# Reordering the opening of a ViT tower on TensorE: two fills of x ahead of the table, weights and x by turns

**Profile.** One profiled execution on the slowest core, in us unless ns is written; L12 is line 12 of the kernel. 1 busy time (PEld: TensorE's weight loads), 2 busy tenths in 40 slices (PEclk: granted clock), 3 DMA queues, 4 the chain that ended last, 5 costly groups with the idle time before them and its releaser, 6 DMA issues.

```text
span 351.1 us, 8416 instructions
## 1 busy us (share of the span) xinstructions
PE 315.8 (90%) x3349; PEld 239.6 (68%) x3353; DVE 276.5 (79%) x621; ACT 221.3 (63%) x405; POOL 75.5 (21%) x129
## 2 busy tenths in 40 slices
PE   6998999997998899998997899989988999989866
PEld 1777668886775577885875678867755778746535
DVE  4426545988799799786999799786998897867975
ACT  1451357676968784649778775569588946645932
POOL 1062100143041060033221330130410600360031
PEclk9899999999999999999999999999999999999989
DMA  8980047500000322900001315600003220000002
GB/s 169 263 256 0 1 125 137 103 2 2 0 2 2 99 59 72 199 9 0 0 2 62 83 54 116 121 3 2 0 1 101 57 68 7 2 4 0 0 0 71
DMA packets 46994, 19.78 MB, mean 56 GB/s; under 512 B 38339, under 2 KB 46187, under 8 KB 46955
## 3 DMA queue, kind: packets, MB, share of 16 engines
q1 hardware_dynamic: 46758, 19.07, 23.0%
q10 hardware_dynamic: 196, 0.17, 0.2%
HBM read 14.23 MB, written 5.00 MB: 55 GB/s over the span
## 4 chain that ended last, share of the span: by engine, by line
PE 47%; DVE 33%; ACT 10%; issue 7%; POOL 2%; DVEq 0%; POOLq 0%; ACTq 0%
PE ps L732 11%; PE ps L894 7%; PE ps L837 6%; DVE region L1337 5%; PE ps L919 4%; DVE acc L1305 4%; DVE amax L1314 4%; DVE hs L1289 4%; PE ps L812 4%; DVE acc L1297 3%; PE ps L791 3%; ACT patT L562 2%; POOL small L481 2%; ACT xn L631 2%; DVE st L1161 2%
## 5 line engine op out<-in xcount | busy, mean ns | idle before, releaser
L791 PE MATMUL ps<-wpT,patT 128*128 128x256 f32 (+1 forms) x240 | 55.1, 381 | 0.4 <-ACT patT L568 0.4
L791 PEld LDWEIGHTS ps<-wpT,patT 128*128 128x128 f32 (+1 forms) x240 | 43.0, 182 | 8.4 <-ACT patT L568 0.6
L812 PE MATMUL ps<-xlnT,wqkv 128*128 128x296 f32 x128 | 36.3, 421 | 2.6 <-ACT kb L603 2.6
L616 ACT ACTIVATE pT<-ps 111x606 f32<-111x606 f32 x32 | 21.6, 675 | 26.5 <-PE ps L732 26.5
L1195 DVE TENSOR_REDUCE mxb<-ps 101x16 f32<-101x592 f32 x32 | 24.5, 765 | 12.1 <-PE ps L837 12.1
L1289 DVE TENSOR_TENSOR hs<-ps,rbc 128x592 f32<-128x592 f32 x32 | 24.0, 764 | 11.8 <-PE ps L957 10.9
L485 POOL TENSOR_TENSOR small<-small 128x1 f32<-128x1 f32 x20 | 11.3, 565 | 92.3 <-DVE small L1242 92.3
L812 PEld LDWEIGHTS ps<-xlnT,wqkv 128*128 128x128 f32 x128 | 22.7, 190 | 12.1 <-ACT kb L603 3.9
L837 PE MATMUL ps<-kb,qT 32*64 32x74 f32 (+1 forms) x1024 | 29.0, 233 | 2.1 <-ACT qT L598 0.5
L894 PE MATMUL ps<-vblk_room,pT 111*37 111x51 f32 (+3 forms) x768 | 27.9, 216 | 0.9 <-ACT pT L616 0.9
L654 ACT ACTIVATE acc<-hs,cb,cw 128x592 f32<-128x592 f32 x28 | 23.7, 884 | 7.8 <-DVE hs L1289 5.6
(11 more groups left out here) (128 smaller groups left out, 647.8 us busy)
## 6 DMA issues: line engine op xcount, KB each, us to landing
xr<-in_x_dram SPq DMA_DIRECT2D x18, 288.0 KB, 5.5
region<-in_L_ffn_w_dram SPq DMA_DIRECT2D x2, 1024.0 KB, 15.9
out_dram<-h SPq DMA_DIRECT2D x16, 128.0 KB, 1.8
vscr<-v SPq DMA_DIRECT2D x4, 408.0 KB, 2.6
vblk_room<-vscr SPq DMA_DIRECT2D x12, 127.5 KB
vblk_room<-in_x_dram SPq DMA_DIRECT2D x2, 540.0 KB, 7.1
vblk_room<-vscr SPq DMA_DIRECT2D x12, 76.5 KB
q<-in_L_tok_W_proj_dram SPq DMA_DIRECT2D x1, 768.0 KB, 10.1
```

The costliest lines, as they stand in the source:

```text
L791: ins = pe.matmul(ring_at(g, "patch", t)[0:r, 0:E], patT[:, c, t * P:t * P + r], wpT[:, c, :], start=(c == 0), stop=(c == PC - 1))
L812: ins = pe.matmul(ring_at(g, "qk", i)[:, 0:HALF], wqkv[:, k, m * P:(m + 1) * P], xlnT[:, k, n * HALF:(n + 1) * HALF], start=(k == 0), stop ...
```

**Old kernel.**

| | before |
| --- | --- |
| time, median of 3 runs | 354.37 us (354.09 to 355.31) |
| the profiled execution's own time | 352.92 us |
| its span in the trace | 351.1 us |
| busy TensorE, VectorE, ScalarE, GpSimd | 90%, 79%, 63%, 21% |
| chain that ended last, by engine | TensorE 47%, VectorE 33%, ScalarE 10%, issue 7% |

**Computes.**

```python
def reference(x, cls_tok, W_proj, b_proj, pos_emb, W_qkv, b_qkv, W_out, b_out, w1, conv_w, conv_b, w2):
    patches = patchify(x, 16)                                  # (64, 36, 768)
    h = einsum('bnd,ed->bne', patches, W_proj) + b_proj + pos_emb
    h = concatenate([broadcast(cls_tok), h], axis=1)           # (64, 37, 256)
    h = h + attn(layernorm(h), W_qkv, b_qkv, W_out, b_out)     # 16 heads of 16
    h = h + ffn(layernorm(h), w1, conv_w, conv_b, w2)          # act_quant, ternary weights, 3-tap conv, silu
    return h
```

**Change tried.** On TensorE, pixels.0 and pixels.1 go ahead of the table; warm.0 leaves the list, and `WARM` goes from 12 to 15. After the table, the fills of x and of the weights alternate (pixels.2, wpt.0, pixels.3, wpt.1, pixels.4, wpt.2, pixels.5). The first patch tile follows at once, and the second part of x stands in two threes, one ahead of patch.1 and one ahead of patch.2; warm.1 and warm.2 stay inside them. `WIDE_FILLS` follows that order, so that some fills have another bank. ScalarE copies pixels.0 and .1 ahead of unfold.1; VectorE copies the three parts of the table, then the three of the weights, and does unfold.2 after all six. `LATER_WIDE`, the order of the later groups, comes out as it was.

```diff
-WARM = 12
+WARM = 15
...
-WIDE_FILLS = [("pixels", f) for f in range(PC + 2)] + [
-    ("patch", 0), ("pixels", PC + 2), ("pixels", PC + 3), ("patch", 1), ("pixels", PC + 4), ("pixels", PC + 5),
+WIDE_FILLS = [("pixels", f) for f in range(PC)] + [("patch", 0)] + [("pixels", f) for f in range(PC, PC + 3)] + [
+    ("patch", 1)] + [("pixels", f) for f in range(PC + 3, XFILLS)] + [
     ("turn1", 0), ("patch", 2), ("turn1", 1), ("vals", 0), ("patch", 3), ("turn1", 2),
...
         SCALAR_FIRST = """
-            unfold.1 pixels.0 pixels.1 pixels.2 pixels.3 pixels.4 pixels.5 unfold.3 pixels.6 pixels.7 pixels.8
+            pixels.0 pixels.1 unfold.1 pixels.2 pixels.3 pixels.4 pixels.5 unfold.3 pixels.6 pixels.7 pixels.8
...
         TENSOR_FIRST = """
-            table.0 table.1 warm.0 table.2 wpt.0 wpt.1 pixels.0 wpt.2 pixels.1 pixels.2 pixels.3 pixels.4 pixels.5
-            pixels.6 pixels.7 patch.0 pixels.8 warm.1 pixels.9 patch.1 pixels.10 warm.2 pixels.11 patch.2 turn1.0
+            pixels.0 pixels.1 table.0 table.1 table.2 pixels.2 wpt.0 pixels.3 wpt.1 pixels.4 wpt.2 pixels.5
+            patch.0 pixels.6 pixels.7 warm.1 pixels.8 patch.1 pixels.9 pixels.10 warm.2 pixels.11 patch.2 turn1.0
...
         VECTOR_FIRST = """
-            unfold.0 table.0 wpt.0 table.1 wpt.1 table.2 unfold.2 wpt.2 embed.0 stats1.0 embed.1 mean1.0 stats1.1
+            unfold.0 table.0 table.1 table.2 wpt.0 wpt.1 wpt.2 unfold.2 embed.0 stats1.0 embed.1 mean1.0 stats1.1
```

**Estimate beforehand.** The prediction took the opening to be bound by TensorE: 1.0 (fills) + 0.85 (warm.0) + 1.1 (clock) - 0.8 (waits), about 2.1 us, so 354.4 becomes 352.3 us, range 351.0 to 353.7.

**Effect.** New time over old: 0.9919, so faster.

| | before | changed |
| --- | --- | --- |
| time, median of 11 runs | 354.37 us (352.21 to 355.31) | 351.28 us (350.37 to 360.40) |
| ratio to before | | 0.9919, 95% interval 0.9895 to 0.9942 |
| the profiled execution's own time | 352.92 us | 351.23 us |
| its span | 351.1 us | 349.4 us |

The changed kernel is 0.8% faster, about 2.9 us by the ratio. Two of the eleven executions of the changed kernel, at 359.84 and 360.40 us with a mean clock of 0.962, count as slow and are left out of the ratio; over all eleven its mean is 352.81 us, against 353.85 before. The two traces differ by only 1.7 us, so something differs between executions as well.

The account below looks back on a forecast made before the run.

Parts of the forecast that it names:

- The clock, forecast at 1.1 us: Opening, table: with TensorE kept busy, its eight instructions take 1.86 us at full clock instead of 2.98; about 1.1 us back.
- The moved fills: Opening, ahead of the table: two fills of x, 0.51 us each, move into TensorE's idle time; 1.0 us saved.
- the dropped warm-up pair: Opening, TensorE: warm.0 is dropped and leaves the path; 0.85 us saved.
- the new waits: Opening: pixels.2 waits for VectorE's table copy, about 0.3 us, patch.0 for pixels.5's copy, 0.47; 0.8 us added.
- The gain reaches the end: After the opening: patch tiles, first norm and attention hang on this chain, so the 2.1 us reach the end nearly whole.
- The strongest way to the other side: Opening: table and weights stay longer at half clock, TensorE waits for later unfolds; 355.6 us, slower by over 0.3% 0.05.
- The waits for the later unfold.1 and unfold.2: Opening, part of the slower case: ScalarE's unfold.1 and VectorE's unfold.2 leave TensorE waiting ahead of pixels.3 and pixels.6; no separate size.

**Why the prediction was right, and its sum was not.**

The time (351.28 us, forecast 352.3 with a range of 351.0 to 353.7) and the direction were right. The sum behind them was not: the clock gave more than forecast and the new order less, and the two errors partly cancel. That the time lies within the range is to that extent luck.

The main cause of the measured gain is TensorE's clock in the opening. In the trace of the change it stays at the 2.4 GHz level from the table to the patch tiles; in both traces of the kernel before it falls to the 1.2 GHz level there. In the one that is nearer to the usual execution (354.56 us, mean granted clock 0.981) the second patch tile starts at 24.44 us, against 21.60 in the changed kernel: 2.84 us of the 3.4 by which the spans differ. The other 0.6 us lie behind the opening, in that trace mostly in the tail, where the clock was low for longer as well.

That this is the clock and not the order is shown by the span at equal clock. Among executions with a mean clock of 0.995 the changed kernel takes 349.4 us (median of 7), and the old order with three more warm-up products, or with the idle time filled by 25, takes 349.45 and 349.5 (4 and 1). So the old order is as fast as the new one within about 0.1 us in the executions in which the clock holds, and from 0.995 to 0.981 the spans of the old order go from there to about 353. What differs is how often the clock holds. Of the eleven executions of the change seven reach 0.995 and two 0.990, but two lie at 0.962, at 359.84 and 360.40 us. Of 58 executions of the kernel before none reaches 0.995, 29 lie at 0.981 and none lower.

Point by point:

- **The clock, forecast at 1.1 us: mis-sized.** In the first trace of the kernel before, the table and the warm-up pair inside it take 2.98 + 0.85 + 0.68 = 4.51 us. With 25 warm-up products in place of 12 and nothing else changed, which fills the idle time, the clock was up there, and the same instructions in the same order take 1.73 + 0.53 + 0.43 = 2.69. The low stretch cost 1.82 us there, and the second patch tile started 1.77 us sooner after the change. A second trace of the same program before, a more usual execution at 354.56 us, lost another 1.07 us to the clock ahead of the first patch tile. This is why the times differ by 2.9 us and the first two traces by 1.7: the first trace of the kernel before happened to be one of its better executions (352.92 us, median 354.37). The working from the lines was right for the table's eight instructions; the prediction took one execution's clock for the kernel's.
- **The moved fills (1.0 us), the dropped warm-up pair (0.85) and the new waits (0.8), forecast at 1.05 us together: wrong.** This is the step that failed. From the table's start to the second patch tile the changed kernel takes 11.99 us. The old order with the idle time filled by 25 products takes 13.70, of which 1.64 is the low clock in its first patch tile (4.43 us instead of 2.79); the 12.06 that remain are an estimate of the old order at full clock. So the new order is worth about 0.1 us, or up to 0.4, since the first eight table instructions took 1.73 us in that trace, right behind the products, and 2.01 in the changed kernel. Putting the two fills behind the table again, with the rest of the change kept, cost 0.3 us only, and the warm-up pair is 0.53 us at full clock. The two waits were forecast rightly in kind and at 0.8 us together measure 0.96: 0.35 for VectorE's copy of the table and 0.61 for ScalarE's copy of pixels.5 in front of the first patch tile. What the sum put at nothing is that weights and fills by turns take longer: 0.59 and about 0.52 us each, where two of the weights in a row took 0.87 and seven fills in a row 3.10.
- **What the prediction left out.** One fill fewer stands ahead of the second patch tile, on which VectorE's first norm hangs. With four fills there instead of three that tile started 0.37 us later, counted from the table's start. So the 0.1 to 0.4 us above already hold a gain that was not forecast.
- **The gain reaches the end: right.** Between the first traces of the two kernels it was 1.77 us at the second patch tile and 1.7 at the end of the span.
- **The strongest way to the other side, short transposes that don't hold the clock: real, but not what nine of the eleven runs show.** The new order with 12 warm-up products and the fills behind the table fell into it in its profiled execution: granted clock 0.50 from the table into the first patch tile, although TensorE was busy all the time from 9 to 21 us, and 357.70 us. Five of its twelve executions took 357.14 us or more. Whether the two executions of the changed kernel at 359.84 and 360.40 us are the same was not traced and stays open. The waits for the later unfold.1 and unfold.2 ahead of pixels.3 and pixels.6 do not show in the trace of the change.
- **Which part of the change keeps the clock up** is settled only in part. Ratios to the kernel before: three more warm-up products alone 0.9954 (0.9921 to 0.9987), the new order alone 1.000 (0.9964 to 1.0037), both 0.9941 (0.9918 to 0.9964), both and the fills in the idle time 0.9919 (0.9895 to 0.9942). The products alone give somewhat over half of the gain. The rest, which would be due to having the order as well, is not shown, since the interval of the products alone overlaps that of the whole change. The intervals of the last two overlap as well, so the fills' part is not shown by the times, nor by the counts: 7 of 11 executions against 4 of 10 reach 0.995. The whole change with 12 products was not run.

**What to carry to other kernels.**

Before the durations of an opening are added up, look at the granted clock of that stretch, and at the mean clock of several executions and not of one: compare orders among executions of equal clock, and then count how often each order gets that clock, with every execution in the count, the slowest too. Work moved into an idle stretch is worth little if its place is taken by waits for copies that the old order had hidden. Where a wait could end with several copies, compare the end of each with the start of the work: here the chain named a copy that had ended 0.4 us before the work began, while another ended 0.1 us before it. A low stretch can move instead of vanishing, so look where it went.

**What the runs showed of the hardware that was not expected.**

- The clock's changes are not tied to the program's own steps. The same 12 warm-up products, started at 1.71 us, took 5.29 us in one execution and 4.26 in another. The granted clock reads 1.00 while they run, in both. Yet 5.29 us are 0.44 a product, and two products of that size later took 0.85 us at a granted clock of 0.50 and 0.53 at 1.00. By these rows, as an estimate, most of the twelve ran at the lower level in the first execution, and the mean clocks of this document leave that stretch out. The Trainium skill, TensorE: Matmul & The Clock Gate, Part 1, says that the chip's watch on TensorE's activity doesn't restart with the kernel and that the moment of the change therefore differs between runs; these two durations agree. The same part puts the cost of the ramp at under 1% of a typical span and advises against fitting a model to one count of slow products. Here the gain, 0.8%, agrees in size, and it is mainly a matter of that clock.
- Idle time alone did not decide it. The clock fell in the table with 2.48 us of idle time ahead of it (12 products) and with 2.08 (15 products), and it stayed up with 3.12 (15 products and the new order).
- Being busy did not decide it either. At the end of seven fills without a gap (3.09 us) the granted clock fell to 0.50 for most of the first patch tile, and with the new order and 12 warm-up products it stayed at 0.50 from 9 to 21 us, through table, fills and weights, with TensorE busy for 12 us of 12.
